# A macaron block on one core: GpSimd's additions in instructions of 256 columns, and another order of loads, splits and products in attention

**Profiler page.** How to read it: one execution, slowest core, us unless ns; L and a number is a source line. 1 busy time by engine, 2 the same in 40 slices (tenths; PEclk the granted TensorE clock), 3 DMA queues, 4 the chain that set the end, 5 groups by cost and what they waited for, 6 DMA issues and landing times.

```text
span 999.7 us, 15262 instructions
## 1 busy us (share of the span) xinstructions
PE 909.6 (91%) x4992; PEld 695.4 (70%) x4992; DVE 717.8 (72%) x1449; ACT 418.1 (42%) x1127; POOL 404.2 (40%) x335
## 2 busy tenths in 40 slices
PE   3799999998899999999979998999999788999997
PEld 2577777775334787887767787887777656787885
DVE  5688887779998888455773686388279687777561
ACT  4433334321225336235763465357246533343331
POOL 2155555686442330000353245136144161555465
PEclk9799999999999999999999999999999989999999
DMA  9433322333224431854012125033241674433432
GB/s 294 159 127 127 127 85 85 137 119 114 95 95 158 153 121 43 318 213 163 1 41 66 35 59 141 1 84 84 93 88 43 223 228 119 141 134 129 144 108 106
DMA packets 43012, 119.97 MB, mean 120 GB/s; under 512 B 7233, under 2 KB 16449, under 8 KB 41537
## 3 DMA queue, kind: packets, MB, share of 16 engines
q1 hardware_dynamic: 42944, 119.11, 36.5%
HBM read 87.64 MB, written 31.46 MB: 119 GB/s over the span
## 4 chain that ended last, share of the span: by engine, by line
PE 61%; DVE 21%; issue 6%; ACT 5%; DMA 3%; POOL 2%; SPq 1%; POOLq 0%; DVEq 0%; ACTq 0%
PE a_p_g L1890 18%; PE a_p_g L669 11%; PE c_p_m L1329 4%; PE c_p_m L1331 3%; PE c_p_m L1333 3%; PE c_p_m L1332 3%; PE a_p_s L1914 3%; PE f_p_m L669 3%; PE a_p_o L1938 3%; ACT f_xT L539 2%; PE a_p_t L1924 2%; DVE f_a_lo L413 2%; DMA f_w_raw<-in_w_t_dram 1%; DVE f_y L438 1%; DVE a_oT_lo L1817 1%
## 5 line engine op out<-in xcount | busy, mean ns | idle before, releaser
L1622 POOL TENSOR_TENSOR a_s<-a_s,a_sums 128x512 f32<-128x512 f32 x64 | 66.6, 1040 | 246.0 <-DVE a_sums L1797 246.0
L296 POOL TENSOR_TENSOR f_y<-f_y,f_res 128x512 f32<-128x512 f32 x64 | 83.5, 1304 | 140.1 <-DVE f_y L526 139.7
L1691 ACT ACTIVATE a_s<-a_s,a_nmx 128x128 f32<-128x128 f32 x256 | 99.3, 391 | 30.7 <-DVE a_nmx L1793 30.7
L669 PE MATMUL f_p_m<-f_wsign,f_a_hi 128*128 128x512 f32 x256 | 105.5, 412 | 0.0
L669 PE MATMUL a_p_g<-f_wsign,f_a_hi 128*128 128x512 f32 x256 | 102.5, 400 | 0.0
L669 PE MATMUL f_p_m<-f_wsign,f_a_lo 128*128 128x512 f32 x256 | 101.7, 397 | 0.0
L1890 PE MATMUL a_p_g<-c_xs_hi,x_room 128*128 128x512 f32 x256 | 95.7, 420 | 6.1 <-POOL c_xs_lo L1604 5.8
L669 PE MATMUL a_p_g<-f_wsign,f_a_lo 128*128 128x512 f32 x256 | 100.4, 392 | 0.0
L288 POOL TENSOR_TENSOR f_res<-f_res,f_hbias 128x512 f32<-128x512 f32 x64 | 85.9, 1342 | 0.0
L1329 PE MATMUL c_p_m<-c_vf,c_ring_f 128*128 128x512 f32 (+1 forms) x192 | 74.2, 543 | 6.6 <-DVE c_ring_f L1001 6.6
L1331 PE MATMUL c_p_m<-c_vh,c_ring 128*128 128x512 f32 x192 | 75.4, 393 | 5.2 <-issue 2.9
(11 more groups left out here) (223 smaller groups left out, 2218.6 us busy)
## 6 DMA issues: line engine op xcount, KB each, us to landing
c_raw<-in_conv_w_dram SPq DMA_DIRECT2D x24, 768.0 KB, 4.3
f_w_raw<-in_w_t_dram SPq DMA_DIRECT2D x8, 1024.0 KB, 10.1
f_res<-in_x_dram SPq DMA_DIRECT2D x16, 512.0 KB, 3.9
x_after_ffn<-f_y SPq DMA_DIRECT2D x8, 1024.0 KB, 6.2
f_xin<-x_after_attention SPq DMA_DIRECT2D x8, 1024.0 KB, 5.9
f_res<-x_after_attention SPq DMA_DIRECT2D x16, 512.0 KB, 4.1
out_dram<-f_y SPq DMA_DIRECT2D x8, 1024.0 KB, 6.3
f_xin<-in_x_dram SPq DMA_DIRECT2D x7, 1024.0 KB, 5.3
```

The lines of the kernel that those rows point to most:

```text
L296: pool.tensor_tensor(y[:, p, t, h], y[:, p, t, h], res[:, t, h], ALU.add).then_inc(y_done, 1)
L669: last = pe.matmul(p_m[:, q % 2, :], part[p][:, k, q // 2 * P:q // 2 * P + P], wsign[:, k, q % 2 * HALF:q % 2 * HALF + HALF], start=(k == ...
L1622: pool.tensor_tensor(s[:, r], s[:, r], sums[:, r].unsqueeze(2).broadcast_to([P, 4, P]), ALU.mult).then_inc(probs_ready, 1)
L1691: done = act.activation(s[:, r, h, :], s[:, r, h, :], ACT.Exp, bias=nmx[:, r, h:h + 1], scale=SCALE, accum_out=sums[:, r, h:h + 1])
```

**Old kernel.**

| | before |
|---|---|
| median of 3 runs | 1001.03 us (1000.56 to 1001.19) |
| the profiled execution, its own time | 1001.46 us |
| its span | 999.7 us |
| TensorE busy | 909.6 us (91%) |
| VectorE busy | 717.8 us (72%) |
| ScalarE busy | 418.1 us (42%) |
| GpSimd busy | 404.2 us (40%) |
| chain that ended last, by engine | TensorE 61%, VectorE 21%, issue 6%, ScalarE 5%, DMA 3%, GpSimd 2% |

**Task.**

```python
def ffn(x, weight, bias, gate_w, in_scale8, out_scale8):
    routing = softmax(x @ gate_w.T, axis=1)                   # 8 experts
    return (x * (routing @ in_scale8)) @ sign(weight).T * (routing @ out_scale8) + bias

def attention(x):
    x = conv1d(x, conv_w, "SAME", taps=3) + conv_b            # 1024 -> 768 channels
    q, k, v = split(x, 3)                                     # blocks of 128 tokens, 256 channels each
    qh, kh, vh = q @ wq + bq, k @ wk + bk, v @ wv + bv        # 16 heads of 64
    p = softmax(causal(qh * 0.125 @ kh.T))
    return (p @ vh @ wo + bo) @ proj_w + proj_b

x = x + 0.5 * ffn(layernorm(x))
x = x + attention(layernorm(x))
x = x + 0.5 * ffn(layernorm(x))
```

**Patch.** There are two parts. GpSimd's subtractions and additions of 512 and 1024 columns are each made in instructions of 256 columns, with the semaphore raised by the last; the scaling of the probabilities stays at 512. In attention, the order of the q and k products is permuted within each four; in the first group the next group's q and k products move one round later; the rounds in which the next group is split change; in the last group the weight of the second network is loaded ahead of two stores, its first two signs, scales and statistics move, and two residual loads move to before the end of the group. The diff, which leaves out nothing but the unchanged lines:

```diff
--- before.py
+++ after.py
@@ -70,6 +70,12 @@
 def exists(g):
 
     return not isinstance(g, int) or 0 <= g < NG
+
+
+def halves(cols):
+
+    middle = (cols.start + cols.stop) // 2
+    return slice(cols.start, middle), slice(middle, cols.stop)
 
 
 SET_UP = ("first_loaded", "gate_loaded", "bias_loaded", "scales_loaded", "rows_zeroed", "adder_scales", "bias_halved", "w_signed",
@@ -274,7 +280,8 @@
             quads = bass.ds(g * (FTOK // 4) + 1, FTOK // 4)
             pool.wait_ge(n_copied, 4 * g + 5)
             for to, of in ((2, 0), (3, 1)):
-                last = pool.tensor_tensor(Xp[:, :, to, quads], Xp[:, :, to, quads], Xp[:, :, of, quads], ALU.subtract)
+                for k in (slice(0, KD // 2), slice(KD // 2, KD)):
+                    last = pool.tensor_tensor(Xp[:, k, to, quads], Xp[:, k, to, quads], Xp[:, k, of, quads], ALU.subtract)
             last.then_inc(differenced, 1)
 
         def body(g, p):
@@ -285,7 +292,9 @@
             for q in range(4):
                 t, h = q // 2, slice(q % 2 * HALF, q % 2 * HALF + HALF)
                 pool.wait_ge(res_loaded[t], 16 * g + 16)
-                pool.tensor_tensor(res[:, t, h], res[:, t, h], hbias[:, h], ALU.add).then_inc(res_biased, 1)
+                for part in halves(h):
+                    last = pool.tensor_tensor(res[:, t, part], res[:, t, part], hbias[:, part], ALU.add)
+                last.then_inc(res_biased, 1)
                 if q == 0 and X is not None and exists(g - 2):
                     differences(g - 2)
                 if q == 0 and X is not None and exists(g - 1):
@@ -293,7 +302,9 @@
                     pool.tensor_tensor(nrstd[:], nvpe[:], minus_half[:], ALU.pow).then_inc(n_rstd, 1)
                 pool.wait_ge(res_biased, 4 * g + q + 1)
                 pool.wait_ge(m_scaled, 4 * g + q + 1)
-                pool.tensor_tensor(y[:, p, t, h], y[:, p, t, h], res[:, t, h], ALU.add).then_inc(y_done, 1)
+                for part in halves(h):
+                    last = pool.tensor_tensor(y[:, p, t, part], y[:, p, t, part], res[:, t, part], ALU.add)
+                last.then_inc(y_done, 1)
                 if q == 1 and X is not None and late(g):
                     conv.outer_sum(pool, 0)
                 if q >= 2 and X is not None and late(g):
@@ -991,7 +1002,9 @@
             pool.wait_ge(self.outer_scaled, n + 1)
         else:
             pool.wait_ge(self.raw_loaded[h], 16 * (n // 2) + 16)
-        pool.tensor_tensor(self.raw[:, h, 0, :], self.raw[:, h, 0, :], self.raw[:, h, 2, :], ALU.add).then_inc(self.outer_made, 1)
+        for part in halves(slice(0, KQ * P)):
+            last = pool.tensor_tensor(self.raw[:, h, 0, part], self.raw[:, h, 0, part], self.raw[:, h, 2, part], ALU.add)
+        last.then_inc(self.outer_made, 1)
 
     def first_filter(self, dve, n, f):
         i, h = 2 * n + f, n % 2
@@ -1061,9 +1074,13 @@
             def shift(k):
 
                 wait(pool, plane_step, 7 * k - 5)
-                pool.tensor_tensor(room[:, 0], plane(k, 3, 0), plane(k, 1, 0), ALU.add).then_inc(shifted, 1)
+                for part in halves(slice(0, QUADS4)):
+                    last = pool.tensor_tensor(room[:, 0, part], plane(k, 3, 0)[:, part], plane(k, 1, 0)[:, part], ALU.add)
+                last.then_inc(shifted, 1)
                 wait(pool, plane_step, 7 * k - 3)
-                pool.tensor_tensor(room[:, 1], plane(k, 0, 2), plane(k, 0), ALU.subtract).then_inc(shifted, 1)
+                for part in halves(slice(0, QUADS4)):
+                    last = pool.tensor_tensor(room[:, 1, part], plane(k, 0, 2)[:, part], plane(k, 0)[:, part], ALU.subtract)
+                last.then_inc(shifted, 1)
 
             pool.wait_ge(first.ends.differenced, 8)
             for k in range(KD):
@@ -1362,7 +1379,7 @@
 
     rounds = [[] for _ in range(ROUNDS)]
     for u in range(4 * QUADS - 4):
-        rounds[u].append(("qk", 0, u + 4))
+        rounds[u].append(("qk", 0, u + 4 + (0, 1, -1, 0)[u % 4]))
     if first:
         for n in range(GT):
             rounds[n].append(("v", 0, GT + n))
@@ -1372,7 +1389,7 @@
     after = [("wo", 0, m) for m in range(WC)]
     if not last:
         for n, part in enumerate((0, 2, 1, 3)):
-            rounds[(13 if first else 14) + n].append(("qk", 1, part))
+            rounds[14 + n].append(("qk", 1, part))
         rounds[ROUNDS - 1].append(("v", 1, 0))
         after = [("v", 1, n) for n in range(1, 2 * GT)] + after
     return rounds, after
@@ -1382,7 +1399,7 @@
 AFTER = [("proj", 0, n) for n in range(2 * GT)]
 TAKES_FIRST = (0, 2, 4, 6, 8, 10, 14, 15)
 LOW_ROUNDS = (8, 12, 16, 19)
-SPLIT_ROUNDS = (10, 11, 12, 13, 14, 15)
+SPLIT_ROUNDS = (9, 10, 11, 12, 14, 15)
 
 
 def flat(first, last):
@@ -1548,22 +1565,26 @@
                     load_x(g - 1, 2)
                     store_x(g - 1, 1)
                     load_x(g - 1, 3)
-                    store_x(g - 1, 2)
-                if not last:
+                if last:
+                    sp.wait_ge(gen_full, number(g, False, True, ("qk", 0, 4 * QUADS - 1)) + 1)
+                    for n in range(KD // 2):
+                        s2.load_w(n)
+                else:
                     load_y(g + 1, 2)
                     load_y(g + 1, 3)
                 if not first:
-                    store_x(g - 1, 3)
+                    store_x(g - 1, 2)
+                if last:
+                    load_x(g, 0)
                 if not last:
                     load_y(g + 1, 4)
                     load_y(g + 1, 5)
+                if not first:
+                    store_x(g - 1, 3)
+                if last:
+                    load_x(g, 1)
 
             groups(sp, body)
-            sp.wait_ge(gen_full, number(AG - 1, False, True, ("qk", 0, 4 * QUADS - 1)) + 1)
-            for n in range(KD // 2):
-                s2.load_w(n)
-            load_x(AG - 1, 0)
-            load_x(AG - 1, 1)
             sp.wait_ge(pv_done, UNITS * AG)
             load_x(AG - 1, 2)
             load_x(AG - 1, 3)
@@ -1601,12 +1622,17 @@
             def split_low(g, c):
                 pool.wait_ge(xs_hi, NCH * g + c + 1)
                 high, low = (x[:, c, :].rearrange("p (t s m) -> p t s m", t=GT, s=4) for x in xs)
-                pool.tensor_tensor(low, tokens(c), high.bitcast(F32), ALU.subtract).then_inc(xs_lo, 1)
+                for t in (slice(0, GT // 2), slice(GT // 2, GT)):
+                    last = pool.tensor_tensor(low[:, t], tokens(c)[:, t], high.bitcast(F32)[:, t], ALU.subtract)
+                last.then_inc(xs_lo, 1)
 
             def add_bias(g, t):
                 n, room, before = place(g, t)
                 pool.wait_ge(x_loaded[n], 64 * before + 64)
-                pool.tensor_tensor(room, room, bps[:], ALU.add).then_inc(x_biased[n], 1)
+                for half in halves(slice(0, D)):
+                    for part in halves(half):
+                        last = pool.tensor_tensor(room[:, part], room[:, part], bps[:, part], ALU.add)
+                last.then_inc(x_biased[n], 1)
 
             def body(g, first, last):
                 if last:
@@ -1626,7 +1652,7 @@
                             split_low(g + 1, c)
                     if not first and u in (5, 9):
                         add_bias(g - 1, (5, 9).index(u) + 2)
-                    if last and u == 3:
+                    if last and u == 5:
                         s2.set_half()
                         s2.power(0)
                 if last:
@@ -1697,9 +1723,6 @@
                             take(g, n + 1, flat(first, last).index(step) % 2, step)
                     if last and u >= UNITS:
                         s2.copy_t(0, 0, u - UNITS)
-                    if last and u == UNITS + 1:
-                        s2.sign_w(0)
-                        s2.sign_w(1)
                     if u >= V_LAG + 3 and (u - V_LAG - 3) % 4 == 0:
                         quad = (u - V_LAG - 3) // 4
                         act.wait_ge(pv_done, UNITS * g + 4 * quad + 4)
@@ -1718,6 +1741,8 @@
                     n = number(g, first, last, step)
                     if last and step == ("wo", 0, 0):
                         s2.copy_logits(0)
+                        s2.sign_w(0)
+                        s2.sign_w(1)
                         s2.copy_t(1, 1, 0)
                         s2.copy_t(1, 1, 1)
                         s2.sign_w(2)
@@ -1803,12 +1828,12 @@
                         dve.wait_ge(pt_full, n + 1)
                         wait(dve, pv_done, n - w % 2 - 2)
                         dve.tensor_copy(pt[:, w % SLOTS].rearrange("p h t -> p (h t)"), p_t[:, w % 2, :]).then_inc(pt_copied, 1)
-                    if last and u in (0, 1):
-                        s2.tile_stats(0, 0, u)
+                    if last and u in (0, 4):
+                        s2.tile_stats(0, 0, u // 4)
                         if u:
                             s2.mean_var(0)
-                    if last and u in (4, 5):
-                        s2.normalise_tile(0, 0, u - 4)
```

(4 more changed lines are left out.)

**After the run.** The kernel now needs 1.4% less time.

The kernel with the change takes 986.14 us (median of 4 runs, 985.30 to 987.67) beside 1000.79 us (1000.51 to 1001.19); the ratio is 0.9855, 95% interval 0.9838 to 0.9872, so 14.5 us faster. The profiled execution took a span of 984.5 us where it was 999.7 us. The table cuts both profiled executions at the same instructions.

The account below looks back on a forecast made before the run. TensorE, busy 910 of 999.7 us, was taken to bound the kernel. Terms of 1 + 4 + 1 + 1 + 3 = 10 us, some coming back as waits, left 6 us net: 995 us, range 989 to 1001.

Parts of the forecast that it names:

- VectorE may reach its operands sooner beside the shorter instructions: Cut GpSimd instructions: VectorE may get its operands sooner beside them, rarely showing; counted at 1 us for all of it.
- I can read no fixed price per instruction: GpSimd's additions: 2619 ns for 1024 columns and 1304 ns for 512, so length sets the time and cutting costs little.
- The first group gives 4 us: Attention's first group: splits one round earlier and products one later free about 4 of the 5.8 us TensorE waited.
- earlier splits 1 us at the later turns: Turns to attention's later groups: loads of yc stand in the chain; earlier splits take about 1 us off.
- Spread out, the statistics of two tiles free about 1 us: Attention's last group: statistics of 1.28 and 1.19 us stand right behind each other in the chain; spreading frees about 1 us.
- The weight load hides 3 of its 5.80 us: Second network's weight load: loading during attention and signing later hides perhaps 3 of its 5.80 us in the chain.
- 6 us net, from 10 in sum: Whole kernel: gains of 10 us, some expected back as waits for q, k and attention output's low parts, leaving 6 us.

**Why the prediction missed.**

The direction was right and the size was not: I forecast 995 us, with 989 as the low end, and the kernel takes 986.14 us.

**The step that failed: "VectorE may reach its operands sooner beside the shorter instructions, but it would rarely show; 1 us for all of it."** With only GpSimd's instructions cut to 256 columns and attention's order as before, the kernel took 990.52 us beside 1002.00, a ratio of 0.989 (0.9862 to 0.9919): 11 us and not 1. That is the main cause of the measured outcome. VectorE stands still until the GpSimd instruction in flight has ended, when it needs what GpSimd holds. That shows as busy time of VectorE, not as a wait: a product of 128x16 took 1.93 us beside GpSimd's additions of 1024 columns at the turn to network 2, and ended as one of them ended, where the shortest of its kind took 0.17 us. Over its sixteen instructions the mean was 1001 ns before the change and 187 ns after. I looked for the value of the cut in TensorE's waits on GpSimd and in GpSimd's price per column. The waits stood one engine further on, behind VectorE, whose 21% of the chain I had in front of me and did not take apart.

The Trainium skill, SBUF — State Buffer, "Who interferes with whom", says that a VectorE instruction with two SBUF inputs contends with a GpSimd instruction that reads SBUF, that one in a two-port mode contends with GpSimd too (VectorE has one pair of ports to SBUF of its own and shares the second with GpSimd), that whichever issues first holds the shared pair of ports for its whole instruction, and that a VectorE instruction with at most one SBUF input outside those modes does not contend. The trace agrees on both sides: the maximum over 128x16 (input in PSUM) took 0.16 us and the reciprocal (one input in SBUF) 0.17 us while additions of GpSimd were in flight, and the product (two inputs in SBUF) was held for 1.93 us. A cast with one SBUF input was held too, for 2.27 us; that it ran in a two-port mode, as it would have to by that rule, no row here shows.

Where the 11 us arose, by the profiled executions: 6.6 us in network 1 (172.8 to 166.2 us), 1.6 us in the convolution, 5.5 us at the turn (from attention's last masked score to the first scaled output of network 2, 64.0 to 58.5 us), none in attention, which took 0.9 us longer, or network 2. The rest of the difference is the start up to the first scaled output, 51.3 us beside 49.7, which went from 49.2 to 53.2 us in profiled executions without regard to the cuts. The first and the last of these gains were tested alone; that of the convolution was not. With network 1 alone cut it took 166.1 us and the kernel was 4.4 us faster; with its bias additions made longer, 1024 columns, it took 177.4 us and the kernel was 4.0 us slower; with only the additions of bias to attention's residual tiles cut from 1024 to 256 columns, the turn took 58.0 us and the kernel was 7.3 us faster (5.2 to 9.4).

Of the 5.5 us at the turn, VectorE's shorter stand gave 2.8, and TensorE's clock 2.6, on the twelve products and sixteen transposes that follow (7.0 and 4.4 us): behind a wait of 4.33 us for the routing's softmax TensorE ran at a granted clock of 0.50, the lower of its two levels (1.2 GHz), and with the cuts, behind a wait of 1.5 us, at 1.00 (2.4 GHz).

**"I can read no fixed price per instruction."** The rows I took were inflated by the same waits (2619 ns for 1024 columns, 1304 ns for 512). The shortest instructions give about 180 ns fixed and 540 ns for each 256 columns. GpSimd paid it, 404.2 to 453.6 us busy; it had the time to spare, so this error cost the forecast little that can be seen; at the turn its longer work does reach further, as told below.

**"The first group gives 4 us, earlier splits 1 us at the later turns."** Right in the mechanism for the first group: the 5.8 us for which TensorE waited on two low splits are gone, and that group took 60.9 us where it took 66.2. In the changed kernel the two next groups together took 169.4 us beside 170.7. But my view that the tables (the order of the products and the rounds of the splits) bring this by themselves was wrong: with the tables alone the kernel took as long as before (ratio 0.9998, 0.9984 to 1.0013). In its profile the next two groups took 6.0 us more in sum, ScalarE waited 5.1 and 5.2 us there for the loads of the split's input, and two of these loads stood in the chain with 3.22 and 3.11 us; with the loads moved ahead of the stores as well, it waited 0.2 and 0.3 us. Tables, loads and the steps of the last group together, with no instruction cut, gave 4.8 us (2.8 to 6.8).

**"Spread out, the statistics of two tiles free about 1 us."** They do not stand right behind each other in the kernel before: the first ends at 731.65 us and the second starts at 734.79. Spread out, they are still both in the chain with 1.28 and 1.19 us, and the last group, from its run of 90 products to its last masked score, took 75.2 us beside 75.6.

**"The weight load hides 3 of its 5.80 us."** It left the chain, and nothing came of it there. From the last masked score to the power that follows the next statistics took 17.8 us before (782.15 to 799.97) and 17.4 us after (768.21 to 785.59): the low parts of the attention output, the values' products and the transposes took its place. Behind that the new order puts the preparation of the scale rows between the softmax and the second low part of the output product. From the chain of waits of the changed kernel (start us, us, what):

```profile
797.98 1.73 DVE f_ics L381
799.71 1.20 DVE f_ocs L381
800.90 0.67 DVE c_xs_lo L1791
```

TensorE waited 3.2 us for that last step. This is where the two parts of the change get in each other's way: cutting alone made the turn 5.5 us shorter, the order alone 3.5 us, both together 1.1 us. The four profiles, cut at the same instructions (us):

| turn | to the softmax's product | to the first projection product | 12 projection products, 16 transposes | to the end of the turn |
|---|---|---|---|---|
| before | 25.7 | 7.6 | 7.0 | 23.7 |
| cuts alone | 25.8 | 4.7 | 4.4 | 23.6 |
| new order alone | 28.5 | 4.0 | 4.4 | 23.6 |
| both | 26.1 | 7.5 | 5.7 | 23.6 |

The second column holds the end of the softmax: from its product to its last low part 6.8 us before, 3.9 with the cuts alone, 0.8 with the new order alone, 3.8 with both. So the new order removes the same stall in another way. Its residual loads come earlier, GpSimd's four additions of 1024 columns had ended at 806.2 us, and the product began at 807.57 us with nothing in its way; the price was 4.0 us more for two normalisations before that. With both parts the sixteen additions of 256 columns ran to 798.6 us, beyond the softmax (794.2 to 798.0 us), and behind it VectorE prepared the scale rows in 2.9 us. That those rows are the rest of it is read from the chain, as no run put them back; with the new order alone they stood in the same place, took 2.0 us, and TensorE waited 0.9 us. The third column shows TensorE's clock: its first six products took 2.90 us before and with both (granted clock 0.50 and 0.52, behind waits of 4.3 and 3.2 us), and 1.61 to 1.63 us with either part alone, at 1.00.

**"6 us net, from 10 in sum."** The re-ordering, forecast at 9 us in gross and 5 net, came to 4.8. That this is near is in part luck: two of its terms, 4 of the 9 us, gave nothing that shows, and 3.5 us came at the turn by GpSimd's additions ending before the softmax, which the sum did not have. A wait for q did come back: TensorE waited 5.6 us for it in the changed kernel and not at all in the one before; its 2.7 us of waits for k were gone, and those for the low parts of the attention output stayed (10.2 and 10.3 us). Had the cuts been put at 11 us, the forecast would have been 985 us.

One caution: runs of the tables-only kernel spread from 998.4 to 1004.2 us on their chip, so a stretch of attention or of the turn in one profiled execution is good to some us; that of network 1 repeated to 0.2 us in every kernel with the same GpSimd instructions.

**What to carry to other kernels.**

- When VectorE and GpSimd work side by side, look at VectorE's tiny instructions. One of 16 columns that takes 1 us in the mean was a wait in disguise here, and its end told which GpSimd instruction it sat behind.
- GpSimd's instructions then belong cut, even where GpSimd is off the critical path and pays some 180 ns more for each: what matters is the longest one in flight while VectorE is on the path. Cut the longest first; here one helper with 1024 columns was worth 7.3 us. Better still is to have none in flight then: with the additions done before the softmax its end took 0.8 us, beside short ones 3.8 to 3.9 us, beside long ones 6.8.
- A wait of TensorE can cost twice, once by itself and once by the clock behind it: here 2.8 and 2.6 us at one place.
- An earlier step pays only if its input is earlier too: check the order of the loads with the order of the work.

**What the runs showed of the hardware.**

- The exclusion works both ways and instruction by instruction. In the convolution of the kernel before, beside each other (timeline 245 to 248 us):

```profile
245.10 0.68 DVE L1183 SCALAR_TENSOR_TENSOR X<-X 128x512 f32<-128x512 f32 x1
245.26 1.64 POOL L1064 TENSOR_TENSOR c_room<-X 128x512 f32<-128x512 f32 x1 [1.24 <-DVE c_p_u L1182]
245.70 1.75 DVE L1184 SCALAR_TENSOR_TENSOR X<-X,c_room 128x512 f32<-128x512 f32 x1
```

GpSimd's sum took 1.64 us where its like took 1.04 us undisturbed: it waited out the rest of VectorE's. VectorE's next took 1.75 us where its like took 0.68: it waited out GpSimd's 1.04. With GpSimd's instructions at 256 columns the mean of that VectorE row fell from 1622 to 1151 ns.

- The worst case seen: two normalisations of 1024 columns, 1.53 us together with GpSimd idle, took 5.51 us beside two GpSimd additions of 1024 columns in the kernel with the new order and no cuts (timeline 795 to 802 us):

```profile
795.97 5.10 POOL L1613 TENSOR_TENSOR a_residual<-a_residual,a_bps 128x1024 f32<-128x1024 f32 x2
796.11 5.51 DVE L351 TENSOR_SCALAR f_xin<-f_xin,f_mv,f_rstd 128x1024 f32<-128x1024 f32 x2
```
